# Attention with the batches written out, its small operations in the scores' ring, and the output copy behind the fourth exponential

### What is the reference?

```python
xn = _layernorm(x, axis=-1)                  # x: 16 batches, 1024 tokens, 256 channels, float32
q = (xn @ Wq); k = (xn @ Wk); v = (xn @ Wv)  # 16 query heads, 4 key/value groups, 16 channels a head
weights = softmax(einsum('bqhd,bkhd->bhqk', q, k) * 16 ** -0.5)
s = einsum('bhqk,bkhd->bqhd', weights, v).reshape(B, T, 256) @ Wo
h = silu(einsum('bsd,hd->bsh', xn, w_gate / 127)) * einsum('bsd,hd->bsh', xn, w_up / 127)
g = silu(einsum('bsh,dh->bsd', h, w_down / 127))
return x + s * g
```

### What does the change do?

The hardware loops over batches become plain Python loops, so every wait is on a constant and there are no back edges. The turned maxima and the output projections take a use each in the scores' ring of three banks, after the fourth score of their step, and the second ring holds maxima units alone. ScalarE reads the turned maxima twice (a float32 copy and the float16 high part) and copies each projection out of PSUM; GpSimd makes the low part, multiplies by the gate and adds the input, tile by tile. The projections of a batch stand at steps 5, 8, 11 ... 26 of the next, no longer in steps 3 to 6 of its first two half-steps. ScalarE copies the running output after the fourth exponential of the second step of a half-step, no longer after the third.

```diff
+    TURN_KT = 2
+    PROJECT = {5 + 3 * n: (n // QT, n % QT) for n in range(KT)}
+
+    def has_maxima(b, hs):
+
+        return not (b == batches - 1 and hs // HALVES == GROUPS - 1)
+
+    def turns_maxima(b, s):
+        return s % KT == TURN_KT and not (b == batches - 1 and s // KT == HALF_STEPS - 1)
+
+    def max_use(b, s, j):
+
+        return RING_PROLOGUE + 2 * (SLOTS * b + s) + j
+
+    S_USE = {}
+    for b in range(batches):
+        for s in range(SLOTS):
+            for j in range(PER_GROUP):
+                S_USE[b, s, j] = len(S_USE)
+            if turns_maxima(b, s):
+                S_USE[b, s, "turn"] = len(S_USE)
+            if b and s in PROJECT:
+                S_USE[b, s, "project"] = len(S_USE)
+    for n in range(KT):
+        S_USE[batches, n, "project"] = len(S_USE)
...
+            def send_max(b, hs):
+
+                step = HALF_STEPS * b + hs + 1
+                g, half = step // HALVES % GROUPS, step % HALVES
+                sp.wait_ge(max_split, HALF_STEPS * b + hs + 1)
+                for tile in range(2):
+                    for a in range(MAX_ROWS):
+                        row = tile * maxima.TILE + STACK + a
+                        sp.dma_start(maxima.q_stack[row:row + 1, g, half, 2 * tile:2 * tile + 2].rearrange("p j n -> p (j n)"),
+                                     maxima.max_parts[tile * 2 * QT:(tile + 1) * 2 * QT, half, a]
+                                     ).then_inc(maxima.max_in[half], 16)
...
-            def scores(slot, g, half, kt, j, at):
-
-                n = PER_GROUP * at + j
+            def scores(b, s, j):
+
+                g, half, kt = s // KT // HALVES, s // KT % HALVES, s % KT
+                use = S_USE[b, s, j]
                 rows = slice(j % 2 * maxima.TILE, j % 2 * maxima.TILE + ROWS)
 
-                pe.wait_ge(exp_done, PER_GROUP * slot + (0 if n == 0 else j - S_BANKS + 1) + exp0)
-                pe.matmul(psum[:, n % S_BANKS], maxima.k_stack[rows, g, kt * P:(kt + 1) * P],
+                pe.wait_ge(s_read, use + 1 - S_BANKS + read0)
+                pe.matmul(psum[:, use % S_BANKS], maxima.k_stack[rows, g, kt * P:(kt + 1) * P],
                           maxima.q_stack[rows, g, half, HEAD_AT[j]],
-                          start=True, stop=True).then_inc(scores_done, 1)
-
-            def weighted_values(b, at):
-
-
-                slot, kt, g = SLOTS * b + at, at % KT, at % SLOTS // KT // HALVES
-                pe.wait_ge(exp_done, PER_GROUP * (slot + 1) + exp0)
+                          start=True, stop=True).then_inc(s_filled, 1)
+
+            def weighted_values(b, s):
+
+                kt, g = s % KT, s // KT // HALVES
+                pe.wait_ge(s_read, S_USE[b, s, PER_GROUP - 1] + 1 + read0)
                 if kt == 0:
-                    pe.wait_ge(o_copied, HALF_STEPS * b + at // KT + copied0)
+                    pe.wait_ge(o_copied, HALF_STEPS * b + s // KT + copied0)
                 for j in range(PER_GROUP):
                     ins = pe.matmul(psum[32 * j:32 * j + 32, O_BANK], maxima.v_ones[:, g, kt],
                                     probs[:, kt % NR, HEAD_AT[j]], start=(kt == 0), stop=(kt == KT - 1))
                 ins.then_inc(av_done, 1)
 
-            def project(b, hq, t, use, at, settled):
-
-                bank = ring_bank(at)
-                pe.wait_ge(maxima.ring_free, use - (0 if settled else 1) + ring0)
-                pe.wait_ge(norm_done, HALVES * b + hq + 1 + norm0)
+            def turn_max(b, s):
+
+                step, use = HALF_STEPS * b + s // KT + 1, S_USE[b, s, "turn"]
+                pe.wait_ge(s_read, use + 1 - S_BANKS + read0)
+                pe.wait_ge(maxima.ring_free, max_use(0, KT * (step - HALVES + 1), 0) + maxima.RING0)
+                pe.transpose(psum[0:UNITS, use % S_BANKS, 0:P], maxima.minus_max[:, step % HALVES],
+                             ident[:]).then_inc(s_filled, 1)
+
+            def project(b, hq, t, use):
+
+                pe.wait_ge(s_read, use + 1 - S_BANKS + read0)
+                if t == 0:
+                    pe.wait_ge(norm_done, HALVES * b + hq + 1 + norm0)
                 for k in range(2):
-                    ins = pe.matmul(psum[:, bank, 0:dim], o_norm_t[:, hq, k, t * P:(t + 1) * P], wo[:, k],
+                    ins = pe.matmul(psum[:, use % S_BANKS, 0:dim], o_norm_t[:, hq, k, t * P:(t + 1) * P], wo[:, k],
                                     start=(k == 0), stop=(k == 1))
-                ins.then_inc(y_done, 1)
-
-            def batch(b, first, last):
-                base, at = ring_start(b, first)
+                ins.then_inc(s_filled, 1)
+
+            def late_values(b, s):
+
+                if s >= LAG:
+                    weighted_values(b, s - LAG)
+                elif b:
+                    weighted_values(b - 1, s - LAG + SLOTS)
+
+            pe.wait_ge(wo_in, 16)
+            pe.wait_ge(maxima.ones_done, 2)
+            for b in range(batches):
                 for s in range(SLOTS):
                     hs, kt = s // KT, s % KT
                     g, half = hs // HALVES, hs % HALVES
-                    n_half = HALF_STEPS * b + hs
+                    next_g = (g + 1) % GROUPS
                     if kt == 0:
                         pe.wait_ge(maxima.max_in[half], 2 * MAX_ROWS * 16 * (GROUPS * b + g + 1) + maxima.MAX_IN0)
-                        if half == 0 and has_maxima(hs, last):
-                            pe.wait_ge(maxima.loaded[(g + 1) % GROUPS], 16 * maxima.LOADS * (b + 1 + (g + 1) // GROUPS))
-
-
-                    late = has_maxima(hs, last) and kt > 0 and turns(hs, kt - 1, first, last)
-                    second = None if turns(hs, kt, first, last) else 2
+                        if half == 0 and has_maxima(b, hs):
+                            pe.wait_ge(maxima.loaded[next_g], 16 * maxima.LOADS * (b + 1 + (g + 1) // GROUPS))
                     for j in range(PER_GROUP):
-                        scores(SLOTS * b + s, g, half, kt, j, s)
-                        if j == 0 and late:
-                            maxima.max_scores(pe, (g + 1) % GROUPS, half, 2 * kt - 1, base + at, at)
-                            at += 1
-                        if j in (0, second) and has_maxima(hs, last):
-                            maxima.max_scores(pe, (g + 1) % GROUPS, half, 2 * kt + (j > 0), base + at, at)
-                            at += 1
+                        scores(b, s, j)
+                        if j % 2 == 0 and has_maxima(b, hs):
+                            use = max_use(b, s, j // 2)
+                            maxima.max_scores(pe, next_g, half, 2 * kt + j // 2, use, use)
                         if j == 1:
-                            if s >= LAG or not first:
-                                weighted_values(b, s - LAG)
-                            for name in turns(hs, kt, first, last):
-                                if name == "max":
-                                    maxima.turn_max(pe, half, base + at, at, not has_maxima(hs, last))
-                                else:
-                                    project(b - 1, int(name[-2]), int(name[-1]), base + at, at,
-                                            not has_maxima(hs, last))
-                                at += 1
-                return base, at
-
-            pe.wait_ge(wo_in, 16)
-            pe.wait_ge(maxima.ones_done, 2)
-            batch(0, True, False)
-            with nc.Fori(1, batches - 1, engines=(pe.engine,), hint_back_edge=True) as b:
-                batch(b, False, False)
-            base, at = batch(batches - 1, False, True)
-            for s in range(SLOTS, SLOTS + LAG):
-                weighted_values(batches - 1, s - LAG)
-            for hq in range(2):
-                for t in range(QT):
-                    project(batches - 1, hq, t, base + at, at, hq + t > 0)
-                    at += 1
+                            late_values(b, s)
+                    if turns_maxima(b, s):
+                        turn_max(b, s)
+                    if b and s in PROJECT:
+                        project(b - 1, *PROJECT[s], S_USE[b, s, "project"])
+            for s in range(SLOTS - LAG, SLOTS):
+                weighted_values(batches - 1, s)
+            for n in range(KT):
+                project(batches - 1, n // QT, n % QT, S_USE[batches, n, "project"])
...
         @block.scalar
         def _(act):
-            act.sem_inc(exp_done, exp0)
+            act.sem_inc(s_read, read0)
             act.sem_inc(o_copied, copied0)
 
             def copy_outputs(b, hs):
@@ -977,24 +972,45 @@
                 act.wait_ge(o_sent[half], 16 * (GROUPS * b + g) + o_sent0)
                 nc.scalar.copy(o_sum[:, half], psum[:, O_BANK]).then_inc(o_copied, 1)
 
-            def batch(b, first):
+            def read_maxima(b, s):
+
+                step, use = HALF_STEPS * b + s // KT + 1, S_USE[b, s, "turn"]
+                half, turned = step % HALVES, psum[0:UNITS, use % S_BANKS, 0:P]
```

(188 more changed lines are left out.)

### What does the profiler show before the change?

How to read it: one execution, slowest core, us unless ns; L and a number is a source line. 1 busy time by engine, 2 the same in 40 slices (tenths; PEclk the granted TensorE clock), 3 DMA queues, 4 the chain that set the end, 5 groups by cost and what they waited for, 6 DMA issues and landing times.

```text
span 3485.9 us, 71873 instructions
## 1 busy us (share of the span) xinstructions
PE 3330.9 (96%) x21187; PEld 1095.0 (31%) x21187; DVE 2938.9 (84%) x3381; ACT 2473.0 (71%) x4770; POOL 499.5 (14%) x425
## 2 busy tenths in 40 slices
PE   7999999979999999999999999999999999999996
PEld 3555555532222222222222222222222222222222
DVE  5555555569999999999999999999899999999992
ACT  2444444428888878787878787878787878888785
POOL 3444444420000000001010101010101000000001
PEclk9999999979999999999999999999999999999998
DMA  3222222232222222222222222231312122222211
GB/s 102 81 81 80 84 83 84 83 79 60 59 82 61 79 64 74 63 74 63 79 62 85 63 74 77 65 97 44 93 48 90 54 86 59 86 59 82 61 55 48
DMA packets 323470, 253.22 MB, mean 73 GB/s; under 512 B 126848, under 2 KB 283776, under 8 KB 323200
## 3 DMA queue, kind: packets, MB, share of 16 engines
q1 hardware_dynamic: 323200, 249.56, 24.3%
HBM read 155.06 MB, written 93.32 MB: 71 GB/s over the span
## 4 chain that ended last, share of the span: by engine, by line
PE 60%; issue 6%; DVE 5%; ACT 3%; DMA 1%; SPq 1%; ACTq 1%; POOL 0%; DVEq 0%; POOLq 0%
PE psum L907 25%; PE psum L895 20%; PE psum L123 10%; DVE minus_max L152 5%; PE psum L917 3%; ACT o_sum L978 2%; PE psum L130 1%; ACT probs L987 1%; DMA q_stack<-max_parts 0%; SPq L101 0%; ACTq L986 0%; DMA outputs<-o_sum 0%; SPq L112 0%; DMA inv_wide<-inverses 0%; SPq L103 0%
## 5 line engine op out<-in xcount | busy, mean ns | idle before, releaser
L987 ACT ACTIVATE probs<-psum 128x512 f32<-128x512 f32 x4096 | 2138.1, 606 | 521.7 <-PE psum L895 521.5
L152 DVE TENSOR_REDUCE minus_max<-psum 128x1 f32<-128x1024 f32 x2048 | 2395.9, 1217 | 109.5 <-PE psum L123 84.5
L895 PE MATMUL psum<-q_stack,k_stack 50*128 50x512 f16 x4096 | 1192.8, 383 | 64.6 <-ACT probs L987 25.8
L907 PE MATMUL psum<-probs,v_ones 128*32 128x512 f32 x8192 | 1094.1, 606 | 12.8 <-ACT o_sum L978 2.7
L123 PE MATMUL psum<-k_stack,q_stack 48*128 48x512 f16 x4096 | 984.2, 387 | 30.0 <-DVE minus_max L152 17.4
L895 PEld LDWEIGHTS psum<-q_stack,k_stack 50*128 50x128 f16 x4096 | 294.6, 94 | 1152.7 <-ACT probs L987 966.7
L1065 POOL TENSOR_TENSOR o_norm_t<-o_b,inv_wide 128x1024 f32<-128x1024 f32 x32 | 75.4, 2357 | 2170.4 <-DMA inv_wide<-inverses 2170.4
L123 PEld LDWEIGHTS psum<-k_stack,q_stack 48*128 48x128 f16 x4096 | 219.4, 93 | 406.0 <-DVE minus_max L152 305.9
L442 DVE SCALAR_TENSOR_TENSOR h_t<-psum,silu_gate 128x512 f32<-128x512 f32 x192 | 132.8, 692 | 224.4 <-ACT silu_gate L673 224.4
L564 PE MATMUL psum<-xn_high,w_half 128*128 128x512 f16 x768 | 292.5, 381 | 8.6 <-issue 8.6
L564 PE MATMUL psum<-xn_low,w_half 128*128 128x512 f16 x768 | 292.1, 380 | 0.0
(11 more groups left out here) (70 smaller groups left out, 1307.9 us busy)
## 6 DMA issues: line engine op xcount, KB each, us to landing
q_stack<-q_parts SPq DMA_DIRECT2D x768, 64.0 KB, 2.4
outputs<-o_sum SPq DMA_DIRECT2D x128, 256.0 KB, 2.2
x_t<-x SPq DMA_DIRECT2D x32, 512.0 KB, 4.4
q_parts<-parts SPq DMA_DIRECT2D x64, 256.0 KB, 2.1
gate_rows<-gate_t SPq DMA_DIRECT2D x32, 512.0 KB, 3.1
x_b<-x SPq DMA_DIRECT2D x16, 1024.0 KB, 8.7
gate_b<-gate_rows SPq DMA_DIRECT2D x16, 1024.0 KB, 10.8
o_b<-outputs SPq DMA_DIRECT2D x64, 256.0 KB
```

Of the source, the lines that this page charges most:

```text
L152: self.nc.vector.tensor_reduce(self.minus_max[:, half, unit:unit + 1], self.psum[:, bank:bank + 2].rearrange("p a n -> p (a n)"), AX.X, AL ...
L895: pe.matmul(psum[:, n % S_BANKS], maxima.k_stack[rows, g, kt * P:(kt + 1) * P], maxima.q_stack[rows, g, half, HEAD_AT[j]], start=True, sto ...
L907: ins = pe.matmul(psum[32 * j:32 * j + 32, O_BANK], maxima.v_ones[:, g, kt], probs[:, kt % NR, HEAD_AT[j]], start=(kt == 0), stop=(kt == K ...
L987: nc.scalar.activation(probs[:, kt % NR, j], psum[:, (PER_GROUP * s + j) % S_BANKS], ACT.Exp, scale=SCORE_SCALE).then_inc(exp_done, 1)
```

### What were the times without the change?

| what | value |
|---|---|
| median of 3 runs | 3491.25 us (3490.38 to 3499.39) |
| the profiled execution | 3487.81 us, span 3485.9 us |
| busy: TensorE, VectorE, ScalarE, GpSimd | 96%, 84%, 71%, 14% of the span |
| the same, 1500 to 1700 us | 194.75, 190.37, 165.25, 9.44 us of 200 |
| granted TensorE clock, 1500 to 1700 us | 1.00 |
| reduction of a unit, L152 | 1217 ns mean, x2048 |
| exponential, L987 | 606 ns mean, x4096, pipelined |
| gate product, L1013 | 425 ns mean, x128 |

### Faster or slower?

Change in run time: +1.4%.

The changed kernel took 3544.06 us (median of 4 runs, 3541.05 to 3549.13) against 3492.13 us before (4 runs): a ratio of 1.0142, 95% interval 1.0124 to 1.0159. It is 1.4% slower, clear of the noise, though inside the 2% that the chances of the forecast call "same". The profiled execution has a span of 3543.5 us.

What follows compares the result with a forecast made beforehand. The prediction took VectorE as full in ordinary steps. Savings of 8.2 us a batch, less about 3 for the copy, left some 5 in 15 batches, about 75 us, less 3 for the tail: 3419 us, range 3375 to 3480.

Steps and rivals of the forecast that it cites:

- the saving that it set against the copy: Per batch, at best: 8 x 0.61 for projections, 8 x 0.2 for turns and 1.75 for the back edge, 8.2 us.
- The first step: Ordinary step: VectorE is full, two gapless reductions taking 2.39 us, while ScalarE's four exponentials take 2.07 us.
- The turn's saving of 0.2 us: Turn of the maxima: with its two splits of 0.28 us each off VectorE, each turn costs 0.2 us less.
- The copy's cost: Later output copy delays weighted values by nearly one exponential (0.52 us) in eight half-steps: about 3 us off the saving.
- The projections: Steps with a projection: 0.45 us of VectorE idleness each instead of 1.06, saving 8 x 0.61 us a batch.
- The back edge: Half-step with the loop's back edge: takes 21.33 us, 1.75 us more, which the change saves once per batch.
- longer tail on GpSimd: A longer tail on GpSimd takes 3 us from the total saving of about 75 us.
- its rival: ScalarE becomes the limit through the short ring, losing about 1.2 us more per half-step: roughly 3560 us; slower had chance 0.13.

### Why was the prediction wrong?

The prediction was 3419 us, 73 us faster; the kernel became 52 us slower. The main cause of the loss is the output copy behind the fourth exponential, with a second cause of like size beside it, the late maxima at each batch's start. In the changed kernel, putting the copy back gave 37 us (3506.9 us, ratio to before 1.0039), sending the maxima of a batch's first half-step earlier gave 38 us (3506.4 us, 1.0028), and both gave 87.5 us: 3456.6 us, 1.1% faster than before. With the copy alone moved, the kernel before went from 3495.6 us, measured beside it, to 3552.2 us (1.0153), about as much as the whole change lost. The prediction had counted the copy. What failed in it is the saving that it set against the copy, 8.2 us a batch, of which 2.1 us came (167.68 to 165.54 us with both edits), and it did not have the late maxima.

**The first step, "in an ordinary step VectorE is full", failed as the only bound.** That its reductions followed one another without a gap was read rightly; that VectorE alone set the step was not. With half of each reduction left out of the changed kernel, VectorE was busy 99 us of 200 instead of 178, idle 1.1 us in every step, and an ordinary half-step remained 20.35 us, to the hundredth. In the chain of waits of that run TensorE's pieces follow one another and fill the same 2.39 us. The chain of the kernel before has the same pieces (start us, length us, what): the weighted values L907, scores L895, maxima L123. In this half-step VectorE holds a long piece of it once, behind the turn:

```profile
1555.28 1.22 DVE minus_max L152
...
1561.94 0.99 PE psum L907 x8
1562.93 0.32 PE psum L895
1563.25 0.22 PE psum L123 x2
1563.47 0.22 PE psum L895 x2
1563.69 0.23 PE psum L123 x2
1563.94 0.39 PE psum L895
1564.33 0.99 PE psum L907 x8
```

Two limits lay on top of each other, and work taken from one of them alone buys nothing in an ordinary step. Whether the second is TensorE's own work or a loop with ScalarE through the three score banks stays open. The Trainium skill, in "Perfetto Trace Analysis", section "Identifying the Most-Contended Engine", advises to find the engine with the highest occupancy and to optimize that one first; VectorE, with 190 of 200 us in the kernel before, was that by its rule among the engines that it judges so (it judges TensorE by other measures). Here the measurement decides otherwise: halving that work in the changed kernel did not move the step. The Trainium skill, on the same page, section "Optimization Strategy", says that the same gap, over and over on the engine that should be saturated, can mean too little SBUF or PSUM for the next tile. Here TensorE's 0.67 us wait in each half-step did repeat, but it fell to 0.18 us with the copy's place alone; more banks no run here tried.

**The turn's saving of 0.2 us had the wrong sign.** The prediction took the two splits off VectorE and counted a gain, 1.6 us a batch. With the copy put back, an ordinary half-step of the changed kernel is 19.86 us against 19.58 before: 0.28 us more, 2.3 us a batch. By place most of it is the turn's: from the weighted values ahead of the turn, the two steps there take 5.27 us against 5.08 before, and 5.01 in the kernel before with its batches written out. How it costs that is read from the trace and not shown by a run: the turn takes a use of the three-bank ring, so the score behind it waits for an exponential (0.26 us idle), and ScalarE reads it twice at 0.25 us.

**The copy's cost was seen, and nearly in its size.** "About 3 us" a batch was allowed; between the changed kernel with the maxima sent early and the one with both edits it is 3.0 us (168.56 to 165.54). The mechanism was the one named: the weighted values wait for the copy, 0.67 us on average against 0.18 with the copy behind the third exponential. It is 0.49 us in each of the four half-steps without projections, and less in the four with them, 1.06 us together.

**The projections did save, less than forecast.** The prediction put 0.61 us on each, 4.9 us a batch. The four stretches with projections exceed four ordinary half-steps by 9.24 us a batch before and by 6.46 with both edits: 2.8 us saved. (Some 0.5 us of the 9.24 are waits for maxima, which the kernel before has in a few batches.)

**The back edge was read rightly for this change.** The prediction put 1.75 us a batch on it; the half-step at the batch's end exceeded an ordinary one by 1.80 us before and 0.21 after, 1.6 us saved. Only 1.0 us of that is the writing-out itself: the kernel before with its batches written out alone took 3476.75 us (ratio 0.9965), 12 us saved. No run shows where the rest comes from.

**The late maxima were not in the prediction at all.** Before, four projections lay in the first half-step of a batch, which took 24.65 us; SyncE's queue, with its loads, an output and a gather ahead of the maxima, just kept up (TensorE waited 3.4 us in all for them from 900 to 3000 us). The change spread the projections, so the second half-step wanted its maxima about 3 us earlier (15.5 us after the output copy, 18.7 before), while the queue kept its order: 8.8 us of loads, an output, the gather, then the maxima. In the same stretch of time TensorE waited 24.2 us for them. On average the stretch over a batch's start took 24.96 us, and 22.13 us with the maxima sent ahead of the gather: 2.8 us a batch, in longer standstills and, after most of them, a slow clock. In one batch TensorE stood 1.70 us, then ran at a granted clock of 0.50 (1.2 GHz), where the weighted values took 1.94 us instead of 1.06. The Trainium skill, "TensorE: Matmul & The Clock Gate", section "HAM oscillation — how this bites in real kernels", describes matmuls that start at the half clock after each wait for a DMA; the trace agrees in part: the clock fell to 0.50 after eight of 13 such waits, stayed at 1.00 after five, and never fell there in the run without the waits.

The sum for a batch, by these measurements: +3.0 for the copy, +2.3 for the turn, +2.8 for the late maxima, -2.8 for the projections, -1.6 for the back edge, together +3.7 us; the whole batch went from 167.68 to 171.39 us. The prediction had +3, -1.6, nothing, -4.9 and -1.75, which is -5.2. Its 3 us for a longer tail on GpSimd did not come either: from the last output copy to the end the profiled executions took 33.7 us before and 30.8 after. Of its rival (ScalarE's reads stretch the half-step through the short ring, about 3560 us) the outcome has the size and part of the mechanism, but 38 us came back by reordering a DMA queue alone, which is not in it.

### What carries over to other kernels?

An engine without gaps is not shown to be the only bound: halve its work in a throwaway run, or look in the chain of waits whether another engine's pieces add up to the same time, before counting what is taken from it as gain. Look at the place of a small operation in its engine's order and not only at its length; ask which wait of another engine stands behind it, as a copy put one exponential later cost 0.42 to 0.49 us in an ordinary half-step here. When work is spread out of a long stage, ask which transfer was hidden behind that stage, and move its issue earlier in the queue in the same change.

### What did the hardware show beyond that?

A standstill of TensorE of only 1.70 us was followed by a granted clock of 0.50 from 1647.5 to 1650.4 us, so the wait cost more than its own length: the eight matmuls of the weighted values alone took 0.88 us longer. The length of the standstill did not decide it: at two other batches' starts TensorE stood 2.35 and 2.37 us and the clock stayed at 1.00. And code written out for all batches showed hardly a cost of its own: the kernel before, written out, has an ordinary half-step of 19.60 us against 19.58 with the loop, and a whole batch of 166.65 against 167.68.
